# Second expert layer grouped by pairs of experts, in blocks that finish their rows

### What does this kernel compute?

```python
x = x + _L0_ffn_ref(_layernorm(x, axis=-1), ...)      # x: 8192 tokens x 128

gate_logits = xs @ Wg                                  # 8 experts
weights, sel = jax.lax.top_k(gate_logits, 2)
weights = jax.nn.softmax(weights, axis=1)
h = jax.nn.relu(jnp.einsum('td,edf->etf', xs, W1) + b1[:, None, :])    # 128 -> 512
out_e = jnp.einsum('etf,efd->etd', h, W2) + b2[:, None, :]             # 512 -> 128
picked = out_e[sel, tok[:, None]]
out = jnp.einsum('tk,tkd->td', weights, picked)
```

### What does the change do?

The second layer gets a function of its own, `ffn_pairs`. The attention writes its result into the first 128 columns of a table `rows` of 258 columns; the next 128 hold the normalised row, the last two the gates of the token's lower and higher expert. Tokens are sorted by their pair of experts (28 pairs) into blocks of 256 with one token slot each; 60 blocks are always run (32 full ones and 28 more suffice for every split), and a block that would be unused repeats another one. A block is fetched and transposed once and run in two half-steps, for the lower and then for the higher expert. The output bias enters as a matmul of three fp16 parts, the gates are applied when a half-step's rows leave PSUM, and the finished rows go to `out` by indirect DMA. Empty slots repeat the block's first token. The stage after the loop is gone. In `ffn` only the code of the second call is taken out.

```diff
 class Experts:
...
+        self.b2_parts = sb("b2_parts", [3, NX, P], F16)
+        self.ones3 = sb("ones3", [3, P], F16)
...
 def setup_experts(nc, ctx, tmp, block, A, X, ident, bank):
...
+        sp.dma_start(b2_rest[:, :], A["b2"].rearrange("(o e) d -> o (e d)", o=1)).then_inc(b2_in, 16)
+        for k in range(3):
+            sp.wait_ge(split, 1 + 2 * k + 1)
+            sp.dma_start(X.b2_parts[k:k + 1, :, :].rearrange("o e d -> o (e d)"), b2_part[k][:, :]).then_inc(b2_kept, 16)
...
+        dve.wait_ge(b2_in, 32)
+        nc.vector.tensor_scalar(b2_rest[:, :], b2_rest[:, :], 2.0 ** HSPLIT, None, ALU.mult).then_inc(split, 1)
+        for k in range(3):
+            dve.wait_ge(split, 1 + 2 * k)
+            nc.vector.tensor_copy(b2_part[k][:, :], b2_rest[:, :]).then_inc(split, 1)
+            dve.wait_ge(split, 2 + 2 * k)
+            nc.vector.tensor_tensor(b2_rest[:, :], b2_rest[:, :], b2_part[k][:, :], ALU.subtract).then_inc(split, 1)
...
+NP2 = NX * (NX - 1) // 2
+NBP = 60
+NHS = 2 * NBP
+NAP = BR * NBP
+RW = 2 * E + 2
+FULL = B * T // BS
+SPARE = NBP - FULL
...
+def ffn_pairs(nc, ctx, A, X, ident, bank, name, dst):
...
+            sp.wait_ge(route, R["g_hi"])
+            sp.dma_start(gatet, gates[:, :, :]).then_inc(gates_kept, 16)
+            for k in range(AHEAD):
+                sp.wait_ge(scattered[k], 16 * BR * (NBP // AHEAD))
...
+            def fetch(j):
+                for r in range(BR):
+                    pool.indirect_dma_start(xs[j % AHEAD][:, r, :], None, A["rows"], bass.IndirectOffsetOnAxis(
+                        ap=tokeni[:, BR * j + r:BR * j + r + 1], axis=0)).then_inc(fetched[j % AHEAD], 16)
+
+            def put(j, r):
+                if r:
+                    pool.wait_ge(scattered[j % AHEAD], 16 * (BR * (j // AHEAD) + r))
+                pool.indirect_dma_start(outt, bass.IndirectOffsetOnAxis(ap=tokeni[:, BR * j + r:BR * j + r + 1], axis=0),
+                                        ys[j % AHEAD][:, r, :], None).then_inc(scattered[j % AHEAD], 16)
...
+            pool.wait_ge(gates_kept, 16)
+            pool.wait_ge(route, R["token"])
+            for j in range(AHEAD):
+                fetch(j)
+            for j in range(NBP):
+                pool.wait_ge(y_read, 2 * j + 2)
+                put(j, 0)
+                if j + AHEAD < NBP:
+                    fetch(j + AHEAD)
+                put(j, 1)
...
+            def down(i, p, e):
+                s, k = AHEAD * i + p, p % 2
+                if not early(s):
+                    pe.wait_ge(y_read, s - 1)
+                for r in range(BR):
+                    o = ps_y[k][:, P * r:P * r + P]
+                    nc.tensor.matmul(o, X.ones3[0:3, :], X.b2_parts[0:3, bass.ds(e, 1), :].rearrange("p o d -> p (o d)"),
+                                     start=True, stop=False)
+                    for c in range(FC):
...
+                        for n, (w, h) in enumerate(((0, hh), (0, hl), (1, hh))):
+                            ins = nc.tensor.matmul(o, h[k][:, c, P * r:P * r + P],
...
+            def step(i, p, half, oct):
+                up(i, p, expert(pe, regs, half, p))
+                if p == AHEAD - 2 and within(i, 0, AHEAD):
+                    load_experts(pe, regs, 1 - half, i + 1)
+                if p % 2 == 0 and within(i, p, 2):
+                    turn(*on_by(i, p, half, oct, 2))
+                if not (isinstance(i, int) and AHEAD * i + p < 1):
+                    ii, pp, other, _ = back_by(i, p, half, oct, 1)
+                    down(ii, pp, expert(pe, regs, other, pp))
...
+            did("mask", v.tensor_tensor(mask[:, :, :], pair_row[:, :].unsqueeze(2).to_broadcast([P, NP2, NT]),
+                                        pair[:, :].unsqueeze(1).to_broadcast([P, NP2, NT]), ALU.is_equal))
...
+            pairs(dve, NT // TQ, onehot)
+
+            did("past", v.tensor_tensor(past[:, :, :], block_row[:, :].unsqueeze(2).to_broadcast([P, NBP, NP2]),
+                                        bend[:, :].unsqueeze(1).to_broadcast([P, NBP, NP2]), ALU.is_ge))
+            did("blk", v.tensor_reduce(blk[:, :], past[:, :, :], AX_X, ALU.add))
...
+            def rows(i, p, half, oct):
+                s, k = AHEAD * i + p, p % 2
+                n = 2 * half + p // 2
+                dve.wait_ge(y_ps, s + 1)
+                if k == 1:
+                    dve.wait_ge(y_read, s)
+                    if not (isinstance(s, int) and s < 2 * AHEAD):
+
+                        dve.wait_ge(scattered[n], 16 * BR * oct)
+                for r in range(BR):
+                    x = xs[n][:, r, :]
+                    ins = v.scalar_tensor_tensor(ys[n][:, r, :] if k else half_out[:, r, :], bank[6 + k][:, P * r:P * r + P],
+                                                 x[:, 2 * E + k:2 * E + k + 1], half_out[:, r, :] if k else x[:, 0:E],
+                                                 ALU.mult, ALU.add)
+                ins.then_inc(y_read, 1)
...
+            def step(i, p, half, oct):
+                if p % 2 == 1 and within(i, p, 1):
+                    x_lo(*on_by(i, p, half, oct, 1)[0:2])
+                h_split(i, p, 0)
+                h_split(i, p, 1)
+                if not (isinstance(i, int) and AHEAD * i + p < 1):
+                    rows(*back_by(i, p, half, oct, 1))
...
-        ffn(nc, ctx, A, experts, ident, bank, "ffn2", A["x3"], A["out"], False)
...
+        attention(nc, ctx, A, heads, experts, ident, bank, A["x1"], A["x2"],
+                  A["rows"][:, 0:E].rearrange("(b t) e -> b t e", t=T))
+        ffn_pairs(nc, ctx, A, experts, ident, bank, "ffn2", A["out"])
...
+    A["rows"] = nc.dram_tensor("token_rows", (B * T, RW), F32).ap()
```

More of the change, by code:

```diff
@@ L744 @@
 AHEAD = 4
-LAG = 3
 ROUND = 1.5 * 2.0 ** 23
@@ L759, in __init__ @@
         self.fetched = [sem(f"fetched{g}") for g in range(AHEAD)]
-        self.scattered = [sem(f"scattered{g}") for g in range(AHEAD)]
+        self.row_fetched = [sem(f"row_fetched{g}") for g in range(AHEAD)]
+        self.row_scattered = [sem(f"row_scattered{g}") for g in range(AHEAD)]
         self.gathered = [sem(f"gathered{g}") for g in range(2)]
@@ L763, in __init__ @@
         self.gates = [sb(f"gates{k}", [P, NT]) for k in range(2)]
-        self.calls = 0
         self.wgate = sb("w_router", [P, NX])
@@ L777, in __init__ @@
         self.row = sb("row", [P, 1])
-        self.spare = sb("spare", [P, NA])
 def setup_experts(nc, ctx, tmp, block, A, X, ident, bank):
@@ L791, in setup_experts @@
     iot = sb("iot", [P, NB + CB + NX], mybir.dt.int32)
-    iot2 = sb("iot2", [P, P + NA + 2 * NT + 1 + NA], mybir.dt.int32)
+    iot2 = sb("iot2", [P, P + NA + 2 * NT + 1], mybir.dt.int32)
+    b2_rest = sb("b2_rest", [1, NX * P])
+    b2_part = [sb(f"b2_part{k}", [1, NX * P], F16) for k in range(3)]
     raw_in = [sem("w1_in"), sem("w2_in")]
-    small_in, b2_in, high, low, masked, iotas, copied, turned = (
-        sem(n) for n in ("small_in", "b2_in", "high", "low", "masked", "iotas", "copied", "turned"))
+    split, b2_kept, small_in, b2_in, high, low, masked, iotas, copied, turned = (
+        sem(n) for n in ("b2_split", "b2_kept", "small_in", "b2_in", "high", "low", "masked", "iotas", "copied", "turned"))
     @block.sync
@@ L802, in _ @@
                      A["b2"].rearrange("e d -> (e d)").partition_broadcast(P)).then_inc(b2_in, 16)
-        sp.wait_ge(b2_in, 16)
+        sp.dma_start(b2_rest[:, :], A["b2"].rearrange("(o e) d -> o (e d)", o=1)).then_inc(b2_in, 16)
+        sp.wait_ge(b2_in, 32)
+        for k in range(3):
+            sp.wait_ge(split, 1 + 2 * k + 1)
+            sp.dma_start(X.b2_parts[k:k + 1, :, :].rearrange("o e d -> o (e d)"), b2_part[k][:, :]).then_inc(b2_kept, 16)
+        sp.wait_ge(b2_kept, 16 * 3)
     @block.tensor
@@ L815, in _ @@
         pool.memset(X.onesrow[:, :], 1.0).then_inc(masked, 1)
+        pool.memset(X.ones3[:, :], 2.0 ** SPLIT).then_inc(masked, 1)
         pool.wait_ge(masked, 3)
@@ L827, in _ @@
                   channel_multiplier=1).then_inc(iotas, 1)
-        pool.iota(iot2[:, P + NA + 2 * NT + 1:], pattern=[[P, NA]], base=2 * B * T, channel_multiplier=1).then_inc(iotas, 1)
     @block.scalar
@@ L842, in _ @@
     def _(dve):
-        dve.wait_ge(iotas, 8)
+        dve.wait_ge(iotas, 7)
         nc.vector.tensor_copy(X.block_row[:, :], iot[:, 0:NB]).then_inc(copied, 1)
@@ L850, in _ @@
         nc.vector.tensor_copy(X.row[:, :], iot2[:, P + NA + 2 * NT:P + NA + 2 * NT + 1]).then_inc(copied, 1)
-        nc.vector.tensor_copy(X.spare[:, :], iot2[:, P + NA + 2 * NT + 1:]).then_inc(copied, 1)
         dve.wait_ge(turned, 1)
@@ L866, with ffn @@
          "tile0", "tile1", "tile", "col", "past", "blk", "blki", "den", "w1", "w2",
-         "sums_kept", "one", "inverse", "row0", "row1", "row", "held", "id0", "id", "id_held", "second", "token0", "token"]
-ROUTE_END = {False: ["empty", "spare", "target", "targeti"], True: ["posi"]}
-def ffn(nc, ctx, A, X, ident, bank, name, src, dst, by_slot):
```

(61 more changed lines are left out.)

437 lines of the change are left out of this document (added).

### What did one profiled run look like?

One profiled execution on the slowest core, in us unless ns is written; L12 is line 12 of the kernel. 1 busy time (PEld: TensorE's weight loads), 2 busy tenths in 40 slices (PEclk: granted clock), 3 DMA queues, 4 the chain that ended last, 5 costly groups with the idle time before them and its releaser, 6 DMA issues. The chain is left out here.

```text
span 2486.4 us, 59443 instructions
## 1 busy us (share of the span) xinstructions
PE 1703.9 (69%) x16780; PEld 1378.7 (55%) x16781; DVE 1906.9 (77%) x4981; ACT 1441.4 (58%) x3723; POOL 1397.2 (56%) x1511
## 2 busy tenths in 40 slices
PE   3666675756643459995688888888885657777770
PEld 1535453444533338994477777777774525555560
DVE  5999899899946877885699889888993795444446
ACT  3666666666632237884388778777784235444440
POOL 2545455454530027673388888888874007777771
PEclk8877787777765559997799999999997558888885
DMA  1000001010024103333122112122113201121127
GB/s 27 13 14 19 21 13 26 14 26 13 22 83 109 34 13 87 90 88 58 31 54 54 49 47 53 51 54 53 51 42 88 59 0 48 50 51 49 48 50 216
DMA packets 186764, 122.16 MB, mean 49 GB/s; under 512 B 23936, under 2 KB 175392, under 8 KB 186528
## 3 DMA queue, kind: packets, MB, share of 16 engines
q1 hardware_dynamic: 149632, 69.94, 10.6%
q0 software_dynamic: 17920, 36.74, 6.1%
q10 hardware_dynamic: 18976, 12.59, 1.7%
HBM read 66.22 MB, written 44.04 MB: 44 GB/s over the span
## 5 line engine op out<-in xcount | busy, mean ns | idle before, releaser
L1039 POOL DMA_INDIRECT ffn_xs<-normed,ffn_tokeni x288 | 301.3, 1046 | 400.9 <-DVE posi L1390 148.7
L1814 POOL TENSOR_TENSOR att_pl<-att_p,att_ph 128x384 f16<-128x384 f32 x512 | 462.2, 918 | 113.3 <-ACT att_ph L2034 102.3
L325 POOL TENSOR_TENSOR sq<-states,qS 128x256 f32<-128x256 f32 x256 | 243.1, 950 | 331.6 <-DVE states L726 309.8
L538 ACT ACTIVATE decayed<-states,alpha 128x64 f32<-128x64 f32 x1024 | 272.2, 336 | 197.1 <-DVE states L726 196.1
L1223 ACT ACTIVATE ffn_h<-bank,b_cols 128x256 f32<-128x256 f32 x576 | 227.0, 474 | 184.8 <-PE bank L1133 182.8
L381 PE MATMUL bank<-sq,ident 128*128 128x128 f32 x1024 | 250.0, 415 | 102.8 <-POOL sq L325 102.8
L2128 DVE TENSOR_REDUCE att_mx<-bank 128x3 f32<-128x384 f32 x512 | 277.4, 551 | 47.1 <-PE bank L1875 42.1
L2031 ACT ACTIVATE att_p<-bank 128x384 f32<-128x384 f32 x512 | 252.2, 493 | 105.2 <-PE bank L1908 100.7
L381 PEld LDWEIGHTS bank<-sq,ident 128*128 128x128 f32 x1024 | 221.4, 243 | 136.1 <-POOL sq L325 110.1
L2034 ACT ACTIVATE att_ph<-bank 128x384 f16<-128x384 f32 x512 | 252.5, 493 | 0.0
L1146 PE MATMUL bank<-w_h,ffn_hh 128*128 x1152 | 231.7, 231 | 2.8 <-DVE ffn_hl L1414 2.4
(11 more groups left out here) (337 smaller groups left out, 5162.9 us busy)
## 6 DMA issues: line engine op xcount, KB each, us to landing
slots<-ffn_ys SPq DMA_DIRECT2D x72, 128.0 KB
ffn_x_all<-x SPq DMA_DIRECT2D x16, 512.0 KB, 7.2
normed<-ffn_xn ACTq DMA_DIRECT2D x32, 256.0 KB, 2.3
att_qz<-att_qp SPq DMA_DIRECT2D x256, 32.0 KB, 1.9
ffn_yg<-picked SPq DMA_DIRECT2D x32, 256.0 KB, 4.6
ffn_xs<-normed,ffn_tokeni POOLq DMA_INDIRECT x288, 2.7
xin<-in_x SPq DMA_DIRECT2D x64, 64.0 KB, 1.9
xres<-in_x SPq DMA_DIRECT2D x64, 64.0 KB, 2.0
```

What stands on the lines that cost most here:

```text
L325: nc.gpsimd.tensor_tensor(sq[:, t, :].rearrange("p (h i j) -> p h i j", h=HL, i=D), states[:, t, :].rearrange("p (h i j) -> p h i j", h=HL ...
L538: ins = nc.scalar.activation(decayed[:, 64 * h:64 * h + 64], states[:, (t - 1) % TC, 64 * h:64 * h + 64], ACT.Copy, scale=alpha[p][:, t, h ...
L1039: pool.indirect_dma_start(xs[j % AHEAD][:, r, :], None, A["normed"], bass.IndirectOffsetOnAxis(ap=tokeni[:, BR * j + r:BR * j + r + 1], ax ...
L1814: nc.gpsimd.tensor_tensor(pl[:, h % RP, :], p32[:, h % RP, :], ph[:, h % RP, :], ALU.subtract).then_inc(low_done, 1)
```

### How fast was the old version?

| | us |
|---|---|
| median of 3 runs (2481.28 to 2482.15) | 2481.48 |
| the profiled execution's own time | 2488.12 |
| its span in the profile | 2486.4 |

### What happened to the run time?

Run time went up by 0.76%.

The changed kernel takes 2501.36 us (median of 10 runs, 2493.7 to 2506.63) against 2481.95 us before (10 runs): the ratio is 1.0076, 95% interval 1.0064 to 1.0089. It is slower by 19 us, where 47 us less were forecast.

What follows compares the result with a forecast made beforehand. The prediction took TensorE to bound the second layer's loop, at 360 us. Loop -6, end -45, routing -2 and setup +6 summed to -47 us, so 2435 us, range 2412 to 2468.

Steps and rivals of the forecast that it cites:

- The pace goes from GpSimd to TensorE: Second layer's loop: GpSimd's 240 indirect DMAs would take 319 us, so TensorE would set the pace with 360 us.
- A half-step of about 3.0 us: Second layer's loop: TensorE would need about 3.0 us for each of 120 half-steps, 360 us in all.
- two short bias matmuls: Matmuls added to each half-step of the second layer's loop, counted within its about 3.0 us without a separate price.
- The loop: Second layer's loop, 379 us before, would gain some 10 us at most; counted as -6 us.
- The end: After the second loop: reading rows back and two weighted adds go, some 12 us of scatters and closing stay; -45 us.
- Routing: Second layer's routing: halved one-hot tiles about -28 us, larger and new operations +26 us; -2 us in the sum.
- Setup: Setup ahead of the layers: splitting the biases would add some 6 us of VectorE.
- The named way to a slower end: Second loop: half-step at 3.5 us through DVE waits or slowed fetches, loop 60 us more, kernel 2495 us; slower: chance 0.06.

### Why was the prediction wrong?

The main cause of the slower time is the bias matmul of the second layer, through two effects on TensorE, which sets the pace of the changed loop: each bias matmul has operands of 3 rows among operands of 128 and takes 0.26 us where 0.06 would do, and the 32 of them in the loop's body came with six standstills of 3.5 to 4.0 us in which TensorE's instructions were fetched anew. With the bias left out the kernel took 2409 us instead of 2501. With the same matmul kept, but its operands padded with zeros to 128 rows and the loop's body half as long, it took 2422 us, 2.5% less than the kernel before: the shorter body was worth 38 us, the padding behind it 41.

- **The pace goes from GpSimd to TensorE: right.** Before, four indirect DMAs held a block for 5.26 us. After, GpSimd waits 97 us in 360 us of the loop for VectorE's rows, and the chain of waits is TensorE from end to end.
- **A half-step of about 3.0 us: the step that failed.** A half-step is one expert run on one block. The prediction took the first layer's 3.07 us a block, shared the transposes between two half-steps and added "two short bias matmuls", which leaves them some 0.1 us in all, the price of their 128 columns. Each takes 0.26 us: 0.16 us before the next weights can load behind it and as much to get into it, where matmuls of 128 rows and as many columns start 0.056 us apart. A half-step thus took 3.29 us where nothing else held it up: 1.31 up, 0.11 transposes, 1.87 down. With 128-row operands, 125 of the rows zero, the bias matmul took 0.06 us and the kernel 2451 us, 50 less; three of the six standstills were gone as well in that run.
- **A cost that the prediction had no term for: the loop's own length.** The first layer's loop, from which the price of a step was taken, has 608 matmuls in its body and stood still once, for 4.4 us, in the kernel before. The new body has 624 and was fetched anew at each of its six passes back (63 packets of instructions in the loop, 7 before): six waits of 3.5 to 4.0 us with a stretch at a granted clock of 0.50 behind each. With the body halved and twice as many passes the waits were gone and the kernel took 2463 us, 38 less.
- **The loop.** Forecast at 6 us less than before, it took 62 us more (439 against 377). With the padded bias and the halved body it took 360 us, 17 less than before: 120 half-steps of two experts do cost no more than 72 blocks that waited for GpSimd.
- **The end: right.** Reading back and adding gave way to two scatters in series: 56 us became 12, 44 less where 45 less were forecast.
- **Routing: right in sum.** It took 7.2 us less (2 forecast). The one-hot operations fell from 71 to 36 us of busy time, 36 less where 28 were counted.
- **Setup: right in kind, and the net by luck.** Splitting the bias moved the first layer's first fetch by 6.8 us (6 forecast), from 916.3 to 923.1 us. In these two executions nearly all of it was caught up in the first layer's loop, which stood still once for 4.4 us before and not after; nothing in the change brings that about as far as the runs show.
- **The named way to a slower end.** A half-step of 3.5 us was named with a time of 2495 us, near what came, but by waits for VectorE or by slower fetches. In the steady loop TensorE waited for neither, and VectorE was busy for 69% of it, so that the number came near is luck.

So what failed was the pricing of a new instruction by the columns that it moves, without asking whether it has its neighbours' shape. The terms outside the loop were each right to within 6 us.

Still open: why operands of 3 rows cost this, and what decides whether a long body is fetched anew. The body of 624 matmuls was on every pass back with the 3-row bias and on half of them with the padded one, and one of 608 was once; a body of half the length was not.

### What carries over to other kernels?

Give a small matmul in a dense stream the shape of its neighbours: three rows padded with zeros to 128 cost 0.06 us, three rows alone 0.26 us. Don't trust busy time for TensorE: the loops with and without the gaps both read 100%, and only the weight loads' share (83% against 94%) and the spacing of the starts told them apart. After adding instructions to an unrolled loop body, look at the instruction queue: packets on every pass, with TensorE idle and no semaphore to blame, mean that the body is being fetched anew, and a shorter body may be quicker than a longer one.

### What did the hardware show that was not expected?

A matmul with 3-row operands costs 0.2 us more than one of 128 rows when it stands between 128-row matmuls, half of it ahead of it and half behind. A loop body of 624 matmuls brought nine packets of instructions at each pass back, with 3.5 to 4.0 us of standstill each time and TensorE at half its clock for 3 to 6 us more; one of half the length ran its fourteen passes without a wait. In between there is no sharp line in these runs: with padded operands the same 624 stood still at three of six passes back, and a body of 608 did so once, in the first layer's loop of the kernel before.
